# A two-batch attention and top-2 expert block: batch 1's routing steps spread differently over the expert tiles, its row copies on another engine

## The chip, the cores and the metric

The kernel runs on one core of a Trainium2 chip. The metric is the device time in microseconds (us) of one execution; the median of three runs is 558.4 us. A core has TensorE (PE; its weight loads are shown apart as PEld), VectorE (DVE), ScalarE (ACT), GpSimd (POOL) and SyncE (SP), each with its own instruction stream. Streams meet only at semaphores: an instruction raises one when it is done, another engine waits until it has reached a value.

## What is computed

The input x is 2 batches x 1024 tokens x 128 features, all float32.

```
x = x + attention(layernorm(x))   # 16 heads, latent kv and q, rotary part, causal softmax, W_o
x = x + moe(layernorm(x))
moe: probs = softmax(x @ router.T)            # 8 experts
     top_w, top_idx = top_k(probs, 2)
     y = sum over the 2 experts of w * down( silu(x @ gate) * (x @ up) )   # 128 -> 352 -> 128
```

The expert weights are not renormalised after the choice of two.

## The kernel before, in words

**Attention** runs first: 8 units of 4 heads (units 0 to 3 are batch 0, 4 to 7 batch 1), each in 8 steps of 6 places. In the last units, what batch 0 needs for its expert stage is threaded in by hand: output projection, normalisation, logits, the routing steps, the scatter of rows into slots. At about 430 us attention is over, and the **expert stage** begins.

**Slots.** Each batch's 2048 (token, expert) pairs are put into slots so that 128 slots in a row have one expert: 23 tiles a batch (TN), 46 in all. The routing computes for every pair its slot (slot_i) and for every tile its expert (tile_i). It is a chain of 32 small VectorE instructions, each waiting for the one before; the semaphore `route` counts them, and batch 1's are 33 to 64 (STEPS is 32). Step 2 makes the logits less their maximum, on which ScalarE does an exponential (`exps`); step 12 makes the second weight; step 17 is followed by a transposition on TensorE (`turn_choice`), step 19 by the rank product (`rank`); step 28 makes slot_i, step 32 tile_i. The steps are a Python generator (`mix`), and `beats(second, n)` issues the next n of batch 1's; its first 12 are the residual sum and the normalisation, those after them the routing. The dictionary MORE says how many are issued in which tile.

GpSimd then scatters the rows with indirect DMAs (`to_slots`, 16 for batch 1; a row is 128 values, the token's number and the weight, in the buffer xe1), SyncE loads them back by tiles (`load_slots`, the first load of batch 1 holds tiles 23 and 24), and GpSimd scatters each tile's result back to its tokens (`to_tokens`). Its stream has five `to_tokens`, then the 16 `to_slots` of batch 1, then the other 41 `to_tokens`. All its instructions go in that order.

**One tile** n passes the engines so, the products in three terms of high and low parts:

- TensorE `turn_in`, line 1659: transposes the rows into bank XB. ScalarE `x_high`, line 944: xh. VectorE `x_low`, line 1297: xl, bank minus xh.
- TensorE `expand`, lines 1667 to 1673: six products into GB (gate) and UB (up). ScalarE `silu`, line 950: sg. VectorE `hidden`, line 1305: hid.
- TensorE `turn_hidden`, line 1680: into bank HB (bank 6). ScalarE `turned`, lines 956 and 957: hT.
- TensorE `contract`, line 1688: into YB. VectorE `keep`, line 1310: ys, times the slot's weight.

The order in each stream is written out. TensorE in turn n: turn_in(n+2), the load of tile n+2's expert number from SBUF into a register (`expert`, a value_load, which the profile does not show), expand(n+1), turn_hidden(n), contract(n-1). turn_in(n+2) waits for xl of tile n+1, since both use XB. VectorE in turn n: x_low(n+2), hidden(n+1), keep(n-1), the routing steps of this turn. ScalarE in turn n: x_high(n+2), silu(n+1), turned(n).

**Where the two stages meet**, TensorE's stream is: the last products of attention with the values (`quad`, line 1487); `attended(2)`, the output projection of the first half of batch 1 (line 1513), between them; the loads of experts 0 and 1; turn_in(0); `turn_sums` (line 1496); turn_att(3); expand(0); turn_in(1); attended(3); `turn_x(2)` (line 1521), which turns normalised rows for the logits; and in turn 0 also turn_x(3) and `logits(1)` (line 1528). ScalarE copies what turn_x left (`turned_x`) to x2T1.

Of the kernel before, what the change touches and what calls it, by code (L numbers as in the profile page):

```python
# [11 lines left out]
I32 = mybir.dt.int32  # L12
# [4 lines left out]
P = 128  # L17
B, T, D = 2, 1024, 128
NT = B * T // P
TB = T // P  # L20
# [111 lines left out]
def block_kernel(nc, x, w_qkv, w_kdec, w_vdec, w_qdec, g_kv, w_kr, w_qr, cosT, sinT, w_o, router, gate_up, down,  # L132
# [7 lines left out]
    with ExitStack() as ctx:  # L140
# [457 lines left out]
        def _(pool):  # L598
# [127 lines left out]
            for d in range(KT):  # L726
                for j in (HG - 2, HG - 1):
                    clear(UNITS - 1, 1, j, d)

            for n in range(YSPLIT):  # L730
                to_tokens(n)
            for t in range(TB):
# [6 lines left out]
        def _(act):  # L739
# [105 lines left out]
            def turned_x(i):  # L845

                act.wait_ge(x_turned, i + 1)
                c = i % NC
                act.activation(x2T[i // NC][:, CH * c:CH * c + CH], (UB[1] if i == 2 else WK)[:, :],
                               ACT.Copy).then_inc(x2T_ok, 1)  # L850

            def root(i):
# [113 lines left out]
            for n in range(B * TN):  # L966
                if n + 2 < B * TN:
                    x_high(n + 2)
                if n == 0:
                    turned_x(3)  # L970
                if n + 1 < B * TN:
                    silu(n + 1)
                turned(n)
                if n == 1:
                    exps(1)

        @block.vector
        def _(dve):
# [330 lines left out]
                dve.wait_ge(y_full, n + 1)  # L1309
                dve.tensor_scalar(ys[:, n, :], YB[:, 0:D], xs_tile(n)[:, D + 1:ROW], None, ALU.mult).then_inc(y_ok, 1)  # L1310

            def copy_rows():

                dve.wait_ge(xn2_ok, 2 * TB)
                dve.tensor_copy(xe1[:, 1, :, 0:D], xe1[:, 0, :, 0:D]).then_inc(xe_ok, 1)
                dve.wait_ge(route, STEPS + 12)
                dve.tensor_copy(xe1[:, :, :, D + 1:ROW], w12[:, 1, :, :].rearrange("p k (t o) -> p k t o", o=1))\
                   .then_inc(xe_ok, 1)

            def combine(b, c, k):  # L1320

                y1 = (y1_a, y1_c)[b][:, KT * c:KT * c + KT, :]
# [11 lines left out]
            x_low(1)  # L1334
            beats(second, 6)
            hidden(0)
            MORE = {1: 2, 2: 8, 3: 7, 4: 2, 5: 9, 8: 4}
            for n in range(B * TN):
                if n + 2 < B * TN:
                    x_low(n + 2)  # L1340
                if n + 1 < B * TN:
                    hidden(n + 1)
                if n >= 1:
                    keep(n - 1)
                beats(second, MORE.get(n, 0))
                if n == 0:
                    for k in range(2):
                        dve.tensor_copy(xe1[:, k, :, D:D + 1].bitcast(I32), token[:, k, :, :]).then_inc(xe_ok, 1)
                if n == 4:
                    copy_rows()  # L1350
                if TN + 12 <= n < TN + 12 + 2 * NC:
                    combine(0, *divmod(n - TN - 12, 2))
            keep(B * TN - 1)
# [5 lines left out]
        def _(pe):  # L1359
# [147 lines left out]
            def attended(i):  # L1507

                pe.wait_ge(attT_ok, i + 1)
                pe.wait_ge(ld_wo, 32)  # L1510
                for t in range(KT):
                    q = CH * (i % NC) + P * t
                    mm = pe.matmul(WK[:, P * t:P * t + P], attT[i // NC][:, q:q + P], wo[:, :], start=True, stop=True)
                mm.then_inc(wo_done, 1)

            def turn_x(i):
                for t in range(KT):
                    m = KT * (i % NC) + t
                    pe.wait_ge(xn2_ok, KT * i + t + 1)
                    row = xe1[:, 0, m, 0:D] if i // NC else xe0[:, m, 0:D]  # L1520
                    tr = pe.transpose((UB[1] if i == 2 else WK)[:, P * t:P * t + P], row, ident[:, :])
                tr.then_inc(x_turned, 1)

            def logits(b):
# [113 lines left out]


            v = UNITS - 1  # L1640
            attended(2)
            quad(v, 1, 6)
            quad(v, 1, 7)
# [31 lines left out]
            def turn_hidden(n):  # L1675
                pe.wait_ge(hid_ok, n + 1)
                if n >= 1:
                    pe.wait_ge(ht_ok, 2 * n)
                for i in range(3):
                    tr = pe.transpose(HB[0:IT[i], P * i:P * i + P], hid[:, n % 2, P * i:P * i + IT[i]], ident[:, :])  # L1680
                tr.then_inc(ht_done, 1)
# [7 lines left out]
                                   dw[0:IT[i], bass.ds(e * (3 * D) + D * i, D)], start=(i == 0), stop=(i == 2))  # L1689
                mm.then_inc(y_full, 1)  # L1690

            def expert(n):
                b, m = divmod(n, TN)
                if m == 0:
                    pe.wait_ge(route, STEPS * b + STEPS)
                return pe.value_load(tile_i[0:1, b, m:m + 1], min_val=0, max_val=E - 1)

            experts = [expert(0), expert(1)]
            turn_in(0)
            pe.wait_ge(y1_ok, 3)  # L1700
            turn_sums(v, 1)
# [6 lines left out]
            for n in range(B * TN):  # L1708
                if n + 2 < B * TN:
                    turn_in(n + 2)  # L1710
                    experts.append(expert(n + 2))
                if n == 0:
                    pe.wait_ge(x2T_ok, 3)
                if n + 1 < B * TN:
                    expand(n + 1, experts[n + 1])
                if n == 0:
                    pe.wait_ge(y1_ok, 4)
                    turn_x(3)
                turn_hidden(n)
                if n >= 1:  # L1720
                    contract(n - 1, experts[n - 1])
                if n == 0:
                    logits(1)
                if n == 4:
                    turn_choice(1)
                if n == 5:
                    rank(1)
# [71 lines left out]
```

## Time and profile before

| | |
|---|---|
| runs | 564.37, 558.4, 558.3 us; median 558.4 |
| the profiled execution | 562.89 us, its span 561.1 |
| TensorE matmuls busy | 504.4 us, 90% of the span |
| VectorE | 378.4 us, 67% |
| ScalarE | 305.8 us, 55% |
| GpSimd | 251.6 us, 45% |
| mean granted TensorE clock | 0.93 |

The span runs from the first to the last instruction of the profiled execution. A busy TensorE is not one at its peak, since the ends of matmuls are modelled. The granted clock is a share of full speed: 1.00 is 2.4 GHz and 0.50 is 1.2 GHz. In a row of the timeline, "idle before" in brackets is how long the engine stood still ahead of the instruction, with what released it.

### The profile page before, as it was taken

Reading aid. Unit: us, or ns where it says so; the run is one execution under the profiler, and the core shown is the slowest. Engines: PE = TensorE matmul, PEld = TensorE weight load, DVE = VectorE, ACT = ScalarE, POOL = GpSimd, SP = SyncE. Lnnn points to the kernel's source line nnn. Section 1 sums busy time; section 2 is a strip of 40 time slices with the busy share of each in tenths; the row PEclk is TensorE's granted clock in tenths of the full one; section 3 lists DMA queues with packets and bytes.
Section 4 is the critical chain, followed back from the end, with each engine's and each line's share of the span. In section 5 each row is a group of like instructions: output and inputs, shape, how many; then the busy total and the mean of one; then the engine's idle time right before and its main releaser. Section 6 shows DMA issues by size and latency. Waiting matters only on the chain.

```text
span 561.1 us, 10165 instructions
## 1 busy us (share of the span) xinstructions
PE 504.4 (90%) x2770; PEld 310.0 (55%) x2770; DVE 378.4 (67%) x1083; ACT 305.8 (55%) x755; POOL 251.6 (45%) x428
## 2 busy tenths in 40 slices
PE   1999789999989999999979889999888889999990
PEld 1546345544544554544534544454343778999990
DVE  6351677778758878878847786887773566555652
ACT  2723143855844854854843584475585645666650
POOL 7334045336325436436415423635652036776541
PEclk9975575999989999999989999999999889999996
DMA  5059934733842763743750742375527001334113
GB/s 176 19 111 311 297 106 96 188 96 88 190 106 52 170 162 69 180 89 83 171 133 9 176 109 58 72 160 170 203 49 196 8 20 49 106 111 123 49 53 126
DMA packets 43462, 66.52 MB, mean 119 GB/s; under 512 B 14928, under 2 KB 27472, under 8 KB 43184
## 3 DMA queue, kind: packets, MB, share of 16 engines
q1 hardware_dynamic: 40400, 60.59, 42.1%
q0 software_dynamic: 2496, 5.15, 2.8%
q8 instruction: 25, 0.41, 0.3%
q14 instruction: 29, 0.24, 0.1%
q10 hardware_dynamic: 512, 0.13, 0.1%
HBM read 26.10 MB, written 16.99 MB: 77 GB/s over the span
## 4 chain that ended last, share of the span: by engine, by line
PE 69%; DVE 11%; DMA 6%; issue 5%; SPq 4%; ACT 3%; POOL 1%; ACTq 0%; DVEq 0%; POOLq 0%
PE bank L1452 14%; PE bank L1487 12%; PE bank L1473 11%; PE bank L1380 6%; PE bank L1688 5%; DVE m L1059 3%; DVE bank L1064 3%; PE bank L1680 3%; SPq L473 2%; PE bank L1384 2%; DMA stack<-mrow 2%; PE bank L1667 2%; DMA stack<-content 1%; PE bank L1673 1%; PE bank L1670 1%
## 5 line engine op out<-in xcount | busy, mean ns | idle before, releaser
L829 ACT ACTIVATE probs<-bank 128x512 f32<-128x512 f32 (+3 forms) x384 | 172.1, 492 | 136.2 <-PE bank L1473 134.2
L1452 PE MATMUL bank<-stack 120*128 120x512 f32 (+2 forms) x384 | 152.9, 409 | 11.5 <-DVE m L1064 5.5
L1473 PE MATMUL bank<-stack 121*128 121x512 f32 (+2 forms) x384 | 152.5, 427 | 5.5 <-DMA stack<-mrow 2.8
L696 POOL TENSOR_SCALAR_AFFINE_SELECT probs<-probs 128x128 f32<-128x128 f32 x256 | 73.2, 297 | 141.0 <-ACT probs L829 138.6
L1452 PEld LDWEIGHTS bank<-stack 120*128 120x128 f32 x384 | 75.4, 198 | 93.1 <-DVE m L1064 39.9
L1473 PEld LDWEIGHTS bank<-stack 121*128 121x128 f32 x384 | 72.0, 195 | 53.4 <-ACT probs L829 33.1
L1059 DVE TENSOR_REDUCE m<-bank 128x1 f32<-128x512 f32 x128 | 88.2, 689 | 18.6 <-PE bank L1452 17.9
L1064 DVE CUSTOM_DVE_ANT_0 bank<-bank,mask,m 128x128 f32<-128x128 f32 (+3 forms) x128 | 71.2, 556 | 19.8 <-PE bank L1452 10.4
L1064 DVE CUSTOM_DVE_ANT_0 bank<-bank,mask 128x128 f32<-128x128 f32 (+3 forms) x128 | 62.4, 505 | 29.4 <-PE bank L1452 28.3
L1487 PE MATMUL bank<-probs,vals 128*9 128x512 f32 (+3 forms) x768 | 80.0, 489 | 0.0
L1305 DVE TENSOR_TENSOR hid<-bank,sg 128x352 f32<-128x352 f32 x46 | 24.1, 524 | 33.0 <-ACT sg L950 30.5
L622 POOL TENSOR_TENSOR t<-t,t 128x512 f32<-128x512 f32 x32 | 40.9, 1279 | 3.4 <-DVE t L1012 3.3
L1688 PE MATMUL bank<-dw,hT 128*128 (+1 forms) x276 | 39.7, 281 | 0.7 <-DVE ys L1310 0.6
L1380 PE MATMUL bank<-xnT,wkr 128*128 128x512 f32 x64 | 35.5, 645 | 1.7 <-ACT r L843 1.1
L678 POOL DMA_INDIRECT slot_x<-xe,slot_i x32 | 31.8, 993 | 11.4 <-issue 7.7
L1064 DVE DVE_READ_ACCUMULATOR2_ANT m<- 128x1 f32 x256 | 36.3, 142 | 0.0
L1688 PEld LDWEIGHTS bank<-dw,hT 128*128 128x128 f32 (+1 forms) x276 | 35.6, 197 | 1.3 <-issue 1.3
L950 ACT ACTIVATE sg<-bank 128x352 f32<-128x352 f32 x46 | 21.4, 464 | 26.8 <-PE bank L1672 26.7
L629 POOL TENSOR_TENSOR rot_kl<-t,rot_kh 128x512 fp32r<-128x512 f32 x16 | 20.5, 1282 | 28.3 <-ACT rot_kh L778 28.3
L629 POOL TENSOR_TENSOR rot_ql<-t,rot_qh 128x512 fp32r<-128x512 f32 x16 | 20.5, 1280 | 26.3 <-ACT rot_qh L778 26.3
L1012 DVE TENSOR_TENSOR t<-bank,cos 128x512 f32<-128x512 f32 x32 | 22.1, 690 | 14.8 <-PE bank L1380 13.9
L686 POOL DMA_INDIRECT slot_y<-ys,xs_c x23 | 23.1, 1003 | 19.8 <-DVE ys L1310 18.2
(173 smaller groups left out, 714.0 us busy)
## 6 DMA issues: line engine op xcount, KB each, us to landing
stack<-rot_kh SPq DMA_DIRECT2D x64, 128.0 KB, 2.4
stack<-rot_qh SPq DMA_DIRECT2D x64, 128.0 KB, 2.4
stack<-content SPq DMA_DIRECT2D x16, 384.0 KB
stack<-rot_kl SPq DMA_DIRECT2D x32, 128.0 KB, 2.4
content<-probs SPq DMA_DIRECT2D x8, 512.0 KB, 5.3
stack<-rot_ql SPq DMA_DIRECT2D x32, 128.0 KB, 2.5
gu_in<-gate_up SPq DMA_DIRECT2D x8, 352.0 KB, 6.9
slot_x<-empty SPq DMA_DIRECT2D x4, 520.0 KB, 5.0
```

What stands on the lines that cost most here:

```text
L622: pool.tensor_tensor(out=t1[:, i % 3, :], in0=t1[:, i % 3, :], in1=t2[:, :], op=ALU.add).then_inc(s_ready, 1)
L629: pool.tensor_tensor(out=rot[a][1][:, CH * c:CH * c + CH], in0=t1[:, i % 3, :], in1=rot[a][0][:, CH * c:CH * c + CH].bitcast(F32), op=ALU. ...
L678: pool.indirect_dma_start(out=xs_d[b][:, :], out_offset=bass.IndirectOffsetOnAxis(ap=slot_i[:, b, n:n + 1], axis=0), in_=xe1[:, k, t, :] i ...
L696: pool.affine_select(out=tri_p, in_=tri_p, compare_op=ALU.is_ge, fill=0.0, base=0, pattern=[[1, P]], channel_multiplier=-1).then_inc(maske ...
L829: act.activation(probs[c][:, j, p_off(c, kt):p_off(c, kt) + width], ST[n % len(ST)][:, at:at + width], ACT.Exp, scale=SCALE).then_inc(exp_ ...
L1059: dve.tensor_reduce(m4[:, j, t:t + 1], MX[n % len(MX)][:, :], X, ALU.max).then_inc(mx_read, 1)
L1064: dve.tensor_tensor_reduce(at, at, mask[:, CH - width:CH], 1.0, m4[:, j, t:t + 1] if c else NEG, ALU.add, ALU.max, m4[:, j, t:t + 1]).then ...
L1380: mm = pe.matmul(dst[:, :], wkr[:, k, :], xnT[:, t], start=True, stop=True)
L1452: pe.matmul(MX[n % len(MX)][:, 0:width], qs[p][0:QK, j, q0:q0 + P], ks[p][0:QK, j, k0:k0 + width], start=True, stop=True).then_inc(mx_done, 1)
L1473: pe.matmul(ST[n % len(ST)][:, 0:width], ks[p][0:QK + 1, j, P * kt:P * kt + P], qs[p][0:QK + 1, j, q0:q0 + width], start=True, stop=True). ...
L1487: mm = pe.matmul(PV[32 * j:32 * j + VW, CH - width:CH], vals[:, TB * b + kt, HG * g + j, :], probs[c][:, j, p_off(c, kt):p_off(c, kt) + wi ...
L1688: mm = pe.matmul(YB[:, 0:D], hT[0:IT[i], n % 2, P * i:P * i + P], dw[0:IT[i], bass.ds(e * (3 * D) + D * i, D)], start=(i == 0), stop=(i == 2))
```

## The change

Four things. The 32 routing steps of batch 1 are issued 2, 5, 5, 5, 2, 5, 4 and 4 in turns 0 to 6 and 8, instead of 2, 8, 7, 2, 9 and 4 in turns 1 to 5 and 8. The four copies that fill xe1 (token numbers twice, the doubled rows, the weights) go from VectorE's stream to GpSimd's, ahead of the first `to_tokens`; there the copy of the weights waits for step 13 of the routing. The exponential of batch 1's logits moves from turn 1 to turn 0 of ScalarE. The rows turned by turn_x(2) go into bank 6 instead of bank 3, and so TensorE's wait for their copy stands before turn_hidden(0) instead of before expand(1). Along with these, the loads of the first two expert numbers move ahead of attended(2).

```diff
@@ gpsimd, ahead of the first to_tokens @@
+            for k in range(2):
+                pool.tensor_copy(xe1[:, k, :, D:D + 1].bitcast(I32), token[:, k, :, :]).then_inc(xe_ok, 1)
+            pool.wait_ge(xn2_ok, 2 * TB)
+            pool.tensor_copy(xe1[:, 1, :, 0:D], xe1[:, 0, :, 0:D]).then_inc(xe_ok, 1)
+            pool.wait_ge(route, STEPS + 13)
+            pool.tensor_copy(xe1[:, :, :, D + 1:ROW], w12[:, 1, :, :].rearrange("p k (t o) -> p k t o", o=1))\
+                .then_inc(xe_ok, 1)
@@ scalar @@
-                act.activation(x2T[i // NC][:, CH * c:CH * c + CH], (UB[1] if i == 2 else WK)[:, :],
+                act.activation(x2T[i // NC][:, CH * c:CH * c + CH], (HB if i == 2 else WK)[:, :],
...
-                if n == 1:
+                if n == 0:
                     exps(1)
@@ vector: copy_rows() and its call go, the token copies of turn 0 go @@
-            MORE = {1: 2, 2: 8, 3: 7, 4: 2, 5: 9, 8: 4}
+            MORE = {0: 2, 1: 5, 2: 5, 3: 5, 4: 2, 5: 5, 6: 4, 8: 4}
@@ tensor @@
-                    tr = pe.transpose((UB[1] if i == 2 else WK)[:, P * t:P * t + P], row, ident[:, :])
+                    tr = pe.transpose((HB if i == 2 else WK)[:, P * t:P * t + P], row, ident[:, :])
...
             v = UNITS - 1
+            experts = [expert(0), expert(1)]
             attended(2)
             quad(v, 1, 6)
             quad(v, 1, 7)
...
-            experts = [expert(0), expert(1)]
             turn_in(0)
...
-                if n == 0:
-                    pe.wait_ge(x2T_ok, 3)
                 if n + 1 < B * TN:
                     expand(n + 1, experts[n + 1])
                 if n == 0:
                     pe.wait_ge(y1_ok, 4)
                     turn_x(3)
+                    pe.wait_ge(x2T_ok, 3)
                 turn_hidden(n)
```

## Rows read from the trace of the kernel before

**Rows 1.** The page, part 4: the chain that ended last, shares by engine.
```profile
PE 69%; DVE 11%; DMA 6%; issue 5%; SPq 4%; ACT 3%; POOL 1%; ACTq 0%; DVEq 0%; POOLq 0%
```

**Rows 2.** Timeline (start us, us, engine, line, out<-in, count), TensorE, a settled tile.
```profile
476.31 0.28 PE L1659 MATMUL bank<-ident,xs_a 128*128 128x128 f32 x1
...
478.38 0.27 PE L1659 MATMUL bank<-ident,xs_a 128*128 128x128 f32 x1
```

**Rows 3.** Timeline, VectorE, the same tile.
```profile
475.91 0.53 DVE L1305 TENSOR_TENSOR hid<-bank,sg 128x352 f32<-128x352 f32 x1 [0.75 <-ACT sg L950]
...
476.52 0.35 DVE L1310 TENSOR_SCALAR ys<-bank,xs_a 128x128 f32<-128x128 f32 x1
```

**Rows 4.** Timeline, VectorE's xl and the expansion behind it, E(4).
```profile
449.49 0.29 DVE L1297 TENSOR_TENSOR xl<-bank,xh 128x128 fp32r<-128x128 f32 x1 [0.49 <-ACT xh L944]
...
450.68 0.19 PEld L1667 LDWEIGHTS bank<-gu_h,xh 128*128 128x128 f32 x1 [0.36 <-issue]
```

**Rows 5.** Timeline, VectorE in the routing tiles.
```profile
448.26 0.35 DVE L1310 TENSOR_SCALAR ys<-bank,xs_a 128x128 f32<-128x128 f32 x1 [1.14 <-PE bank L1688]
...
453.28 0.22 DVE L1160 TENSOR_TENSOR scr<-scr,tab 128x64 f32<-128x64 f32 x1
453.54 0.22 DVE L1163 TENSOR_REDUCE f<-scr 128x8 f32<-128x64 f32 x1
...
453.93 0.28 DVE L1297 TENSOR_TENSOR xl<-bank,xh 128x128 fp32r<-128x128 f32 x1
```

**Rows 6.** Timeline, TensorE in the routing tiles.
```profile
452.35 0.93 PE L1688 MATMUL bank<-dw,hT 128*128 x6
...
455.24 0.66 PE L1667 MATMUL bank<-gu_h,xh 128*128 x1 [0.57 <-ACT xh L944]
...
459.00 0.27 PE L1659 MATMUL bank<-ident,xs_a 128*128 128x128 f32 x1
...
461.54 0.43 PE L1542 MATMUL bank<-scr,tab 128*128 128x64 f32 x2
...
467.49 0.41 PE L1667 MATMUL bank<-gu_h,xh 128*128 x1
```

**Rows 7.** Windows: length, busy of PE, PEld, DVE, ACT, POOL; PEclk, DMA share, GB/s.
```profile
446.00:447.00 1.00, 1.00 (x7) 0.93 (x6) 0.40 (x1) 0.49 (x2) 0.00 (x0) 0.50 0.00 0
456.00:457.00 1.00, 1.00 (x5) 1.00 (x5) 0.72 (x4) 0.00 (x0) 0.15 (x1) 0.50 0.25 78
```

**Rows 8.** Timeline, TensorE and ScalarE, where attention and expert stage meet.
```profile
429.83 0.83 PE L1487 MATMUL bank<-probs,vals 128*9 128x384 f32 x8
...
432.59 0.60 ACT L837 ACTIVATE oT<-bank 128x512 f32<-128x512 f32 x1 [2.37 <-PE bank L1487]
...
433.54 0.32 PE L1659 MATMUL bank<-ident,xs_a 128*128 128x128 f32 x1 [1.02 <-issue]
...
433.70 0.63 PE L1496 MATMUL bank<-ident,oT 128*128 128x128 f32 x4
```

**Rows 9.** Timeline, ScalarE behind the exponential.
```profile
449.47 1.28 ACT L950 ACT_TABLE_LOAD   x1
...
450.77 0.46 ACT L950 ACTIVATE sg<-bank 128x352 f32<-128x352 f32 x1
```

**Rows 10.** Timeline, TensorE in turn 0: turn_x(3) and the logits.
```profile
440.67 1.01 PE L1521 MATMUL bank<-ident,xe 128*128 128x128 f32 x4 [0.55 <-DVE xe L1102]
...
442.78 1.85 PE L1528 MATMUL bank<-rw,x2T 128*128 128x8 f32 x16
```

**Rows 11.** GpSimd's adds; first slot scatter; tile 23's load (us to landing); its transpositions.
```profile
L622 POOL TENSOR_TENSOR t<-t,t 128x512 f32<-128x512 f32 x32 | 40.9, 1279 | 3.4 <-DVE t L1012 3.3
...
464.58 0.97 POOL L678 DMA_INDIRECT slot_x<-xe,slot_i  x1 [1.71 <-DVE slot_i L1228]
...
xs_c<-slot_x SPq DMA_DIRECT2D x1, 130.0 KB, 2.2
...
L1659 PE MATMUL bank<-ident,xs_c x23: 274/274/275, 495.0 to 541.5; 128*128 128x128 f32 x23
```

More of the change, by code:

```diff
@@ L1310, in keep @@
                 dve.tensor_scalar(ys[:, n, :], YB[:, 0:D], xs_tile(n)[:, D + 1:ROW], None, ALU.mult).then_inc(y_ok, 1)
[L1312 to L1318, printed above, removed]
             def combine(b, c, k):
@@ L1345, in _ @@
                 beats(second, MORE.get(n, 0))
-                if n == 0:
[L1347 to L1350, printed above, removed]
                 if TN + 12 <= n < TN + 12 + 2 * NC:
@@ L1640, in _, with expert @@
             v = UNITS - 1
+            def expert(n):
+                b, m = divmod(n, TN)
+                if m == 0:
+                    pe.wait_ge(route, STEPS * b + STEPS)
+                return pe.value_load(tile_i[0:1, b, m:m + 1], min_val=0, max_val=E - 1)
+            experts = [expert(0), expert(1)]
             attended(2)
@@ L1690, in contract @@
                 mm.then_inc(y_full, 1)
[L1692 to L1696, printed above, removed]
-            experts = [expert(0), expert(1)]
             turn_in(0)
@@ L1711, in _ @@
                     experts.append(expert(n + 2))
-                if n == 0:
-                    pe.wait_ge(x2T_ok, 3)
                 if n + 1 < B * TN:
```

## The prediction, made before the changed kernel had been run

> **What bounds the kernel now.** I read the chain of waits first: TensorE's matmuls are 69% of it, and no other engine comes near [rows 1]. The change touches only the last fifth of the span, so I went to the timeline of that stretch, engine by engine. Times are us from the span's start; E(k) is the start of tile k's expansion (the matmul of line 1667). What the reader should see there is that the expert tiles have two regimes.
>
> In the settled one, TensorE starts a tile's transposition at 476.31 and the next tile's at 478.38: 2.07 a tile, with no gap [rows 2]. VectorE is far from the bound: hid 0.53, ys 0.35 [rows 3] and xl 0.29 [rows 4] make 1.17, and with some 0.02 between instructions 1.2 of 2.07. That leaves about 0.8, three routing steps, since these follow each other at 0.26 (453.28, 453.54) [rows 5].
>
> In the other regime, tiles 1 to 8, the routing of batch 1 is mixed in, and E(4) = 450.68 to E(9) = 467.49 takes 16.81 [rows 4, 6]. The five tiles at the settled pitch and the rank product (461.54 is its second half; the whole takes about 0.75 of the array) would take 5 x 2.07 + 0.75 = 11.1. So 5.7 can be won there at most. It is lost in two ways.
>
> One is a round trip. The subtraction xl that begins at 449.49 ends at 449.78, and the expansion behind it starts at 450.68: 0.90 later, with nothing named as releaser but issue [rows 4]. Between them stand only the transposition that waits for xl and the load of an expert number into a TensorE register. When xl comes early, as in the settled tiles, this is hidden under the matmuls; when VectorE is late, TensorE idles for it. The burst of eight steps shows it: the contraction that begins at 452.35 lasts 0.93, xl begins only at 453.93 and E(5) is 455.24, so the array has little to do for two microseconds [rows 5, 6].
>
> The other is the clock. Behind that gap the granted clock is 0.50 (456 to 457), which is the level of 1.2 GHz, and once before, in tile 1 (446 to 447) [rows 7], and the tile from E(5) = 455.24 to the next transposition at 459.00 takes 3.76 [rows 6], where 2.03 is the full-clock time of the same work (2.07 less the transposition's 0.04 lead [rows 2]). That is 1.73 lost, in tile 5 alone.
>
> **The change part by part.**
>
> *Bursts of at most five.* The steps per tile go from 2, 8, 7, 2, 9, -, 4 (tiles 1, 2, 3, 4, 5, 6, 8) to 2, 5, 5, 5, 2, 5, 4, 4 (tiles 0 to 6, and 8); 32 both times. A tile with five steps costs VectorE 1.17 + 5 x 0.26 + 0.04 = 2.51, more than TensorE's 2.07. So I expect VectorE to set the pitch of those tiles, with xl late and the 0.90 exposed, but by much less than now. From the end of contraction 0 at 448.24 (ys starts at 448.26 [rows 5]): ys, five steps, xl and the round trip, 0.37 + 1.30 + 0.31 + 0.90 = 2.88, so E(4) = 451.12, which is 0.44 **later** than before, for the burst of tile 1 grew from two to five. Then E(5) = 453.63 and E(6) = 456.14, each one VectorE tile of 2.51. E(7) waits for the array and the rank product: 456.14 + 2.03 + 0.75 = 458.92. E(8): five steps behind the rank product, xl and the round trip, 458.92 + 1.30 + 0.31 + 0.90 = 461.43. E(9), behind a burst of four: 2.51 - 0.26 = 2.25, so 463.68. Before it was 467.49: **-3.8**. Of this 1.73 is the clock, if the gaps left (0.3 to 0.5 a tile) don't lower it. Tile 8's burst of four is the same in both.
>
> *Row copies from VectorE to GpSimd.* VectorE is rid of a 1024-column copy, one of 16 columns and two of 8, all in tiles 0 and 4. Tile 4's are part of why E(7) came late; in the sum above they are simply absent. On GpSimd the big copy is not shown anywhere: its nearest rows are 128x512 adds of 1279 ns [rows 11], so 1.3 to 2.6. It waits for batch 1's last normalised rows (about 441: turn_x reads them at 440.67 [rows 10]), and GpSimd has nothing else until the first ys. What is new is the wait for step 13 of the routing, ahead of the five row scatters of batch 0. It falls in tile 3's burst, near 454.0 in the new schedule; the five scatters, 1.27 apart, wait for ys of tile 4 in any case (near 458.7). They cost nothing, for nobody waits for them before the end of the batch. The 16 scatters into slots begin when step 28 is done: near 462.6 + 0.5, against 464.58 [rows 11]. Then tile 23's load, which lands in 2.2, is issued near 484.9 instead of 486.3 and is there at about 487; the transposition that needs it moves from 495.0 [rows 11] to about 491.8. The cover is 4.7; it hides this move whole.
>
> *The exponential in tile 0.* Two table loads of 1.28 either way [rows 9]; their place moves. The logits end at 442.78 + 1.85 = 444.63 [rows 10]; two steps, exp, the waiting copy xh, the table load and silu(2) give 444.63 + 0.57 + 0.28 + 0.28 + 1.28 + 0.46 = 447.5, and hid(2) 448.05. TensorE turns hid(2) only in tile 2, near 449.1. So 1.0 of cover, and I put it at nothing; without the cover (an array at full clock in tile 1, which would reach it near 447.5) 0.6 would show, out of the 1.7 that such a clock gives.
> Here silu starts at 450.77 and its table load ended at 449.47 + 1.28 = 450.75 [rows 9]: nothing but 0.02 lies between. The Trainium skill (ScalarE: Activation LUTs, What ACT_TABLE_LOAD costs) puts a drain of 1.38 on top of the load at every switch. By that rule hid(2) would come at about 450.4, 1.3 past its cover, and the sum would be 1.3 smaller. The trace disagrees, so I go by the trace.
>
> *Turned rows in bank 6.* E(1) no longer waits for ScalarE's copy. It wins nothing: the next thing on TensorE is turn_x(3), which sits idle 0.55 for VectorE's rows (440.67, [rows 10]), and the tile behind it waits for silu. TensorE only waits there longer.
>
> *The two register loads.* They stood behind the last attention products, and the transposition behind them starts at 433.54 after 1.02 of idle [rows 8]. With the loads gone TensorE waits for the copy oT, which ends at 433.19, so turn_sums starts at 433.22 and not 433.70: -0.48 [rows 8]. But now they stand ahead of the output projection of batch 1's first half, where the array has no gap: the products in front of it begin at 429.83 in the timeline, last 0.83, and it starts right behind them. How much shows there no row tells. From below nothing, if the sequencer is far enough ahead; from above two full round trips, 1.8. I take 1.02, what the same two loads show behind the same kind of products. Together **+0.5** (bounds -0.5 and +1.3), all of it on the path through normalise, the second projection and silu(0).
>
> **Sum:** -3.8 + 0.5 = **-3.3**. The profiled execution took 562.89 (span 561.1, 1.8 around it), so 559.6 for it. The median of the runs shown is 558.4, 4.5 below that execution; the difference lies in no stage I can name, and I take the gain off the median: **555.1**.
>
> **Rivals.**
> - *The clock gives nothing back* (chance 0.30). Either the medians' runs have no low stretch at tile 5, or one stays. For it: idle of 0.3 to 0.5 a tile goes on through tiles 4 to 8. Against it: what stood ahead of the low clock of tile 5 is the gap of the eight-step burst, and that goes. Gain 3.3 - 1.73 = 1.5, or, with one tile at 3.76 instead of 2.51, 2.0: 556.4 to 556.9. The Trainium skill (TensorE: Matmul & The Clock Gate, The HAM clock gate) says that the monitor's window runs free of the kernel; by that, executions of one kernel can differ in this, which one trace cannot show.
> - *Everything hides* (0.10). The register loads cost nothing ahead of the projection (-0.5 in place of +0.5), and tile 1, at the low clock before [rows 7], runs at the full one: at most 1.73 - 0.6 more. 3.3 + 1.0 + 1.1 = 5.4: 553.0.
> - *Slower: the low clock settles on the routing tiles* (0.07). Smaller but regular gaps in each of tiles 3 to 8 could hold the array at 1.2 GHz where one large gap cost it only one stretch. A tile then takes 3.76 against 2.51, +1.25 each; from the third such tile on, the 3.3 are gone. All five, and the rank product at twice its 0.75: +6.3 + 0.75 - 3.3 = +3.8, 562.2. Against it: a tile of 3.76 leaves VectorE's 2.51 behind, the gaps vanish, so the low clock ends itself; the transposition at 459.00 takes 0.27 again, as the one at 476.31 does [rows 2, 6].
> - *The gain is swallowed behind the stage* (0.03): tile 23's rows, or GpSimd's scatters at the end. It takes more than 4.7 of lateness at tile 23. 0: 558.4.
>
> **Numbers.** The forecast has 0.50. The range runs from 552.5 (everything hides) to 560: the cases with no clock gain and with the upper bound of the register loads (558.4 - 1.5 + 0.8 = 557.7), and the spread of the runs before, 558.3 to 564.4, of which a median of three can catch a part. About 2% is what a measurement of this kernel can tell from no change, 11 us here; no case reaches it, so within 2% has 0.95, faster 0.02, slower 0.03 for the disturbed clock.
>
> **What would show it.** E(4) near 451.6, E(9) near 464.2 (with the 0.5 of the prologue); tiles 3 to 6 at 2.5 apart with xl to E still 0.9; granted clock 1.00 from 450 to 465; silu(2) near 448 without TensorE waiting for its hid; an idle of about 1 ahead of line 1513's first product of the batch and none of note after the last line 1487 but for oT; slot scatters from about 463; tile 23's load some 4 ahead of its use; from E(9) on, pitch 2.07 unchanged. The forecast is wrong if the pitch of the five-step tiles is 2.9 or more, if a new low clock stands in tiles 2 to 8, or if TensorE waits in tile 2 for ScalarE.

## The result

The changed kernel's median is 555.29 us over 22 runs (550.70 to 559.83), that of the kernel before, on the same chips, 561.87 us over 22 (555.46 to 567.17). The ratio is 0.990, with a 95% interval of 0.988 to 0.993: a gain of 1%, under the 2% bound. In a second comparison (run after_again below) it is 0.994, interval 0.990 to 0.997.

The number to compare with the forecast is the difference. I forecast -3.3. The two medians are 6.6 apart; the ratio of the first comparison stands for -5.5 (interval -4.0 to -7.0), that of the second for -3.6 (-1.7 to -5.5). The ratios leave out the slow executions (over 1.5% above the fastest of their kernel); the profiled ones of old_bursts, loads_late and exp_turn1 below are of that kind, and are long ahead of the common instruction from which they are measured, which starts at 430.9 to 431.8 there. The predicted 555.1 lies so near the measured median because the gain was taken off 558.4, the median of three runs, while 22 runs have theirs 3.5 higher: that is luck.

### The profile after

The spans of the two profiled executions, 561.1 and 551.7, differ by 9.4, 6.2 of it where the two kernels run the same instructions: the last 384-wide attention product starts at 429.83 before [rows 8] and at 423.66 after. Spans and whole runs are therefore poor witnesses here. I measure from this product, the **anchor**, to the end of the span: 131.27 before, 128.04 after. This is called the stage below, and E(k) counted from the anchor is written e(k). Stage change of the profiled pair: **-3.2**.

Timeline of after, TensorE and ScalarE where the stages meet (start us, us, engine, line, ...), as [rows 8]:

```profile
423.66 0.83 PE L1481 MATMUL bank<-probs,vals 128*9 128x384 f32 x8
424.48 1.13 PE L1507 MATMUL bank<-wo,attT 128*128 128x128 f32 x8
...
426.44 0.60 ACT L844 ACTIVATE oT<-bank 128x512 f32<-128x512 f32 x1 [2.40 <-PE bank L1481]
...
427.18 0.63 PE L1490 MATMUL bank<-ident,oT 128*128 128x128 f32 x4 [0.55 <-ACT oT L844]
```

The register loads now stand between the first and the second line, and no idle is there: 423.66 + 0.83 is 424.49. The 1.02 of idle behind the last products is gone, and turn_sums waits for oT instead. It starts 3.52 after the anchor, against 3.87 before.

Turn 0, the logits, and the granted clock behind them, as [rows 10] and [rows 7]:

```profile
434.16 1.01 PE L1515 MATMUL bank<-ident,xe 128*128 128x128 f32 x4 [1.09 <-DVE xe L1109]
...
436.32 2.93 PE L1522 MATMUL bank<-rw,x2T 128*128 128x8 f32 x16
```

```profile
437.00:438.00 1.00, 1.00 (x6) 1.00 (x7) 0.00 (x0) 0.98 (x2) 0.00 (x0) 0.50 0.00 0
441.00:442.00 1.00, 1.00 (x7) 0.92 (x6) 0.00 (x0) 0.99 (x3) 0.00 (x0) 0.50 0.00 0
448.00:449.00 1.00, 0.87 (x6) 0.66 (x5) 0.85 (x5) 0.28 (x1) 0.27 (x1) 1.00 0.00 0
```

TensorE waits 1.09 for VectorE's rows where it waited 0.55: that is where the copy into bank 6 left its time, as said. The logits take 2.93 instead of 1.85. The third number from the end of a window's row is the granted clock: 0.50 at 437 and at 441, so 1.2 GHz holds through the logits and tile 1. At 448, in the tiles with five steps, it is 1.00; the second low stretch of before, [rows 7], has no counterpart.

The routing tiles, VectorE's ys and xl and the expansions, as [rows 4 to 6]:

```profile
443.28 0.35 DVE L1317 TENSOR_SCALAR ys<-bank,xs_a 128x128 f32<-128x128 f32 x1 [0.66 <-PE bank L1689]
...
444.69 0.28 DVE L1304 TENSOR_TENSOR xl<-bank,xh 128x128 fp32r<-128x128 f32 x1
...
445.61 0.35 DVE L1317 TENSOR_SCALAR ys<-bank,xs_a 128x128 f32<-128x128 f32 x1
...
445.87 0.43 PE L1668 MATMUL bank<-gu_h,xh 128*128 x1 [0.19 <-issue]
...
447.52 0.52 DVE L1312 TENSOR_TENSOR hid<-bank,sg 128x352 f32<-128x352 f32 x1 [0.20 <-issue]
...
448.33 0.43 PE L1668 MATMUL bank<-gu_h,xh 128*128 x1
...
450.75 0.42 PE L1668 MATMUL bank<-gu_h,xh 128*128 x1
...
453.60 0.41 PE L1668 MATMUL bank<-gu_h,xh 128*128 x1
...
456.12 0.42 PE L1668 MATMUL bank<-gu_h,xh 128*128 x1 [0.21 <-issue]
...
458.21 0.42 PE L1668 MATMUL bank<-gu_h,xh 128*128 x1
```

The expansions are E(4) to E(9). xl ends at 444.97 and E(4) follows 0.90 later. The tiles with five steps are 2.46 and 2.42 apart. VectorE alone needs less: where it waits for nothing, ys to ys is 2.33 (443.28 to 445.61). The next hid waits 0.20 for silu, which waits for TensorE's expansion, and that came 0.90 behind xl. So the two engines wait for each other in turn, and the 0.90 is a part of the pitch. E(4) to E(9) is 12.34 against 16.81. Behind E(9) little has changed: the rest takes 93.49 against 93.61, and the pitch settles at 2.07 again.

GpSimd and tile 23, as [rows 11]:

```profile
434.85 1.04 POOL L733 COPY xe<-xe 128x1024 f32<-128x1024 f32 x1 [10.16 <-DVE xe L1109]
...
457.39 0.97 POOL L678 DMA_INDIRECT slot_x<-xe,slot_i  x1 [2.22 <-DVE slot_i L1235]
```

```profile
xs_c<-slot_x SPq DMA_DIRECT2D x1, 130.0 KB, 2.3
```

```profile
L1660 PE MATMUL bank<-ident,xs_c x23: 274/274/275, 485.7 to 532.0; 128*128 128x128 f32 x23
...
L502 SPq DMA_DIRECT2D xs_c<-slot_x x4: 360/508/652, 478.8 to 480.3; - x4
```

The big copy takes 1.04. Tile 23's rows are asked for at 478.8, land in 2.3, and are first used at 485.7: 4.6 ahead, as forecast.

### The profile page after: what moved, and what is told of

Same layout as the page of the kernel before. It is cut to its first block, busy times and chain, and to the rows that moved or that the text cites. A ratio compares the mean times of both kernels' runs of the same rounds, so it can differ in the third digit from the quotient of the medians.

```text
span 551.7 us, 10165 instructions
## 1 busy us (share of the span) xinstructions
PE 497.5 (90%) x2770; PEld 306.1 (55%) x2770; DVE 376.7 (68%) x1079; ACT 305.5 (55%) x755; POOL 251.9 (46%) x432
## 4 chain that ended last, share of the span: by engine, by line
PE 71%; DVE 12%; DMA 6%; issue 5%; ACT 4%; SPq 2%; ACTq 0%; POOL 0%; DVEq 0%; POOLq 0%
PE bank L1446 14%; PE bank L1481 12%; PE bank L1467 11%; PE bank L1689 6%; PE bank L1374 5%; DVE m L1066 3%; DVE bank L1071 3%; PE bank L1681 3%; PE bank L1378 2%; PE bank L1668 2%; DMA stack<-content 1%; DMA stack<-mrow 1%; PE bank L1669 1%; PE bank L1674 1%; PE bank L1671 1%
## 5 line engine op out<-in xcount | busy, mean ns | idle before, releaser
L1446 PE MATMUL bank<-stack 120*128 120x512 f32 (+2 forms) x384 | 151.2, 404 | 13.5 <-DVE m L1071 6.1
L1467 PE MATMUL bank<-stack 121*128 121x512 f32 (+2 forms) x384 | 149.4, 418 | 3.1 <-ACT probs L836 2.3
L1446 PEld LDWEIGHTS bank<-stack 120*128 120x128 f32 x384 | 73.7, 194 | 96.4 <-DVE m L1071 40.2
L1467 PEld LDWEIGHTS bank<-stack 121*128 121x128 f32 x384 | 70.4, 190 | 49.2 <-ACT probs L836 32.8
```

The source lines that it names most:

```text
L1446: pe.matmul(MX[n % len(MX)][:, 0:width], qs[p][0:QK, j, q0:q0 + P], ks[p][0:QK, j, k0:k0 + width], start=True, stop=True).then_inc(mx_done, 1)
L1467: pe.matmul(ST[n % len(ST)][:, 0:width], ks[p][0:QK + 1, j, P * kt:P * kt + P], qs[p][0:QK + 1, j, q0:q0 + width], start=True, stop=True). ...
```

## The experiments

Each ran beside the kernel before on the same chip. A ratio is to the kernel before, with its 95% interval. The other columns are from one profiled execution each, in us: turn_sums and e(4) from the anchor, the logits' duration, E(4) to E(9), E(9) to the end, and the stage.

| kernel | turn_sums | logits | e(4) | E(4) to E(9) | E(9) to end | stage | ratio |
|---|---|---|---|---|---|---|---|
| before | 3.87 | 1.85 | 20.85 | 16.81 | 93.61 | 131.27 | 1 |
| after | 3.52 | 2.93 | 22.21 | 12.34 | 93.49 | 128.04 | 0.990 (0.988 to 0.993) |
| after_again | 3.51 | 1.85 | 20.86 | 12.35 | 93.51 | 126.72 | 0.994 (0.990 to 0.997) |
| bursts_exp | 3.86 | 2.53 | 23.63 | 12.53 | 93.66 | 129.82 | 0.994 (0.990 to 0.998) |
| old_bursts | 3.52 | 1.85 | 20.30 | 16.91 | 93.52 | 130.73 | 0.999 (0.994 to 1.003) |
| loads_late | 3.87 | 1.85 | 20.94 | 12.39 | 93.80 | 127.13 | 0.994 (0.990 to 0.998) |
| exp_turn1 | 3.52 | 3.26 | 23.15 | 12.48 | 93.56 | 129.19 | 0.996 (0.992 to 0.999) |
| copies_dve | 3.50 | 3.36 | 22.50 | 12.33 | 93.41 | 128.24 | 0.993 (0.990 to 0.996) |
| bank3 | 3.49 | 1.85 | 20.57 | 12.43 | 93.46 | 126.46 | 0.988 (0.983 to 0.994) |
| before_load_first | 3.87 | 1.85 | 20.49 | 15.06 | 92.56 | 128.11 | 0.993 (0.989 to 0.996) |
| load_first | 3.50 | 3.42 | 23.11 | 11.71 | 92.67 | 127.49 | 0.990 (0.985 to 0.994) |
| warm | 3.52 | 1.85 | 20.37 | 12.36 | 93.82 | 126.55 | 0.990 (0.986 to 0.994) |
| load_first_warm | 3.49 | 1.85 | 19.72 | 11.67 | 92.88 | 124.27 | 0.987 (0.982 to 0.992) |
| smoother | 3.51 | 1.85 | 19.55 | 11.42 | 92.28 | 123.25 | 0.986 (0.981 to 0.991) |

How to read it: the columns E(4) to E(9) and E(9) to the end agree within 0.4 between kernels that have the same bursts and load order, whatever the rest. e(4) and the stage also carry the low clock: logits of 2.5 or more lay under it; where they took 1.85 it came behind them, in tile 1, or not at all (the last three rows). A ratio is known to 0.3 to 0.6% only, so the ratios separate only the extremes.

### after_again: the changed kernel once more

> The changed kernel as it is, beside the others. Ratio to before 0.990. Open: whether the low clock stands on the logits of turn 0 again. If its place is set by the program, the logits take 2.9 us and tile 1's expansion runs at 1.2 GHz; if it moves from execution to execution, they may take 1.9 us.

The logits take 1.85, and the low clock comes behind them, in tile 1:

```profile
435.75 1.85 PE L1522 MATMUL bank<-rw,x2T 128*128 128x8 f32 x16
```

```profile
436.00:437.00 1.00, 1.00 (x11) 1.00 (x11) 0.26 (x1) 0.98 (x3) 0.00 (x0) 1.00 0.00 0
438.00:439.00 1.00, 1.00 (x5) 1.00 (x4) 0.41 (x2) 0.83 (x3) 0.00 (x0) 0.50 0.00 0
```

So its place is not set by the program. The ratio is 0.994 (0.990 to 0.997), where 0.990 was expected. E(4) is 1.35 earlier than in after, and the stage 1.3 shorter: one kernel, two executions. The stage gain of the change is 3.2 or 4.6, depending on it. Both are taken from the one profiled execution of before, in which the low clock lay in tile 1.

### bursts_exp and old_bursts: which part carries the gain

```diff
 # bursts_exp, on the kernel before
-            MORE = {1: 2, 2: 8, 3: 7, 4: 2, 5: 9, 8: 4}
+            MORE = {0: 2, 1: 5, 2: 5, 3: 5, 4: 2, 5: 5, 6: 4, 8: 4}
-                if n == 1:
+                if n == 0:
                     exps(1)
```

> The kernel before with two of the changes: the routing steps spread as after and the exponential in turn 0 (the steps of turn 1 need it); copies on VectorE, register loads and banks as before. Theory (the bursts carry the gain): E(4) to E(9) falls from 16.8 to 12.5 to 13.5 us (the copy of tile 4 adds up to 1.0), and the ratio to before is 0.991 to 0.994. Rival (the copies and the early register loads carry it): E(4) to E(9) stays above 15 us and the ratio is 0.997 or more.

```diff
 # old_bursts, on the changed kernel
-            MORE = {0: 2, 1: 5, 2: 5, 3: 5, 4: 2, 5: 5, 6: 4, 8: 4}
+            MORE = {1: 2, 2: 8, 3: 7, 4: 2, 5: 9, 8: 4}
-                if n == 0:
+                if n == 1:
                     exps(1)
```

> The changed kernel with the old spread of steps (2, 8, 7, 2, 9 and 4) and the exponential back in turn 1; copies on GpSimd, early register loads and bank 6 stay. Theory: these are worth 0.35 us (loads) plus up to 1 us (copies), ratio to before 0.997 to 1.000, E(4) to E(9) near 16 us with the gap of the eight-step burst still there. Rival: ratio 0.993 or less.

bursts_exp has E(4) to E(9) at 12.53, old_bursts at 16.91: the spread of the steps carries this stretch, all but 0.2 of it, and the rival falls. For old_bursts I had expected some 16, with up to 1 from the copies; they gave nothing. The stage of bursts_exp, 129.82, is long because the clock fell twice in that execution, first 5 to 6 behind the anchor and again in the logits (2.53).

old_bursts, timeline of the tile behind the eight steps, and the window in the next:

```profile
454.92 0.28 DVE L1304 TENSOR_TENSOR xl<-bank,xh 128x128 fp32r<-128x128 f32 x1
455.34 0.30 PE L1660 MATMUL bank<-ident,xs_a 128*128 128x128 f32 x1 [1.07 <-DVE xl L1304]
456.20 0.19 PEld L1668 LDWEIGHTS bank<-gu_h,xh 128*128 128x128 f32 x1 [0.75 <-issue]
```

```profile
458.00:459.00 1.00, 1.00 (x7) 0.99 (x6) 0.53 (x1) 0.53 (x3) 0.69 (x2) 0.50 0.20 66
```

That is tile 5 of before over again: 1.07 and 0.75 of idle, then 1.2 GHz. None of the other kernels here falls to it there.

### loads_late: the register loads back

```diff
-            experts = [expert(0), expert(1)]
             attended(2)
...
+            experts = [expert(0), expert(1)]
             turn_in(0)
```

> The changed kernel with the two register loads back behind the last attention products. Theory from the trace of after (the loads are hidden in their new place): about 1 us of idle is back ahead of the first transposition of the expert stage, turn_sums starts 0.3 to 0.5 us later, and the kernel is that much slower than after, ratio to before 0.991 to 0.992. The prediction's term (+0.5 for the move) expects the opposite: this kernel 0.5 us faster than after.

```profile
433.27 0.29 PE L1481 MATMUL bank<-probs,vals 128*9 128x128 f32 x4
434.58 0.32 PE L1659 MATMUL bank<-ident,xs_a 128*128 128x128 f32 x1 [1.02 <-issue]
```

The 1.02 is back to the hundredth, and turn_sums is 0.36 later than in after_again, whose low clock also lay in tile 1; the logits are 0.33 later. So the early loads bring these forward, and the prediction's +0.5 is refuted. How much of that reaches the end is not shown. E(4) is only 0.08 later than in after_again; the stage is 0.41 longer, but 0.29 of it lies behind E(9), where kernels of one kind differ by as much. The ratio, 0.994, is that of after_again beside it and not the 0.991 to 0.992 expected.

### exp_turn1: the exponential back

```diff
-                if n == 0:
+                if n == 1:
                     exps(1)
```

> The changed kernel with the exponential back in turn 1, the steps of turn 0 to 8 as changed. Step 3 (turn 1) now waits for the exponential behind turned(1) and its table load. Theory: xl of tile 4 comes 1.0 to 1.5 us later, so E(4), counted from the last 384-wide attention product (20.9 in the undisturbed run of after), moves to about 22, the rest keeps its 12.4 us; stage 1 us longer than after's 126.7 to 128.0. Rival (the place of the exponential is nothing to the time): E(4) stays at 20.9.

```profile
450.77 0.26 ACT L964 ACTIVATE hT<-bank 96x128 f32<-96x128 f32 x1
451.06 1.28 ACT L868 ACT_TABLE_LOAD   x1
452.35 0.26 ACT L868 ACTIVATE scr<-scr 128x64 f32<-128x64 f32 x1
452.64 0.22 DVE L1151 TENSOR_REDUCE sm<-scr 128x8 f32<-128x64 f32 x1 [0.57 <-ACT scr L868]
452.79 1.28 ACT L957 ACT_TABLE_LOAD   x1
...
454.96 0.43 PE L1668 MATMUL bank<-gu_h,xh 128*128 x1 [0.51 <-issue]
```

VectorE stands 0.57 for the exponential, and E(4) comes 3.41 behind E(3) (19.74) instead of 2.76 in both executions of after. So the move is worth 0.65, in the direction of the theory and below its 1.0 to 1.5. Its e(4) of 23.15 has the low clock of the logits (3.26) in it as well.

### copies_dve: the row copies back on VectorE

```diff
 # the four copies leave GpSimd's stream; in VectorE's:
+                if n == 0:
+                    for k in range(2):
+                        dve.tensor_copy(xe1[:, k, :, D:D + 1].bitcast(I32), token[:, k, :, :]).then_inc(xe_ok, 1)
+                if n == 4:
+                    copy_rows()
```

> The changed kernel with the row copies back on VectorE at their old places (turns 0 and 4). Theory: turn 4 has two steps only, the copy of 0.7 us makes xl of that tile late by less than the rank product covers; E(4) to E(9) stays 12.3 to 12.6 us and the ratio is that of after. Rival (taking the copies off VectorE is a part of the gain): E(4) to E(9) is 13.0 or more.

```profile
456.81 0.68 DVE L1315 COPY xe<-xe 128x1024 f32<-128x1024 f32 x1
457.41 0.17 DVE L1317 COPY xe<-w 128x16 f32<-128x16 f32 x1
457.48 0.28 DVE L1297 TENSOR_TENSOR xl<-bank,xh 128x128 fp32r<-128x128 f32 x1
```

E(4) to E(9) is 12.33. With two steps in that turn the copy fits under the rank product. The move to GpSimd shows no gain in this stretch.

### bank3: the turned rows back in bank 3

```diff
-(HB if i == 2 else WK)
+(UB[1] if i == 2 else WK)
...
+                if n == 0:
+                    pe.wait_ge(x2T_ok, 3)
                 if n + 1 < B * TN:
                     expand(n + 1, experts[n + 1])
...
                     turn_x(3)
-                    pe.wait_ge(x2T_ok, 3)
```

> The changed kernel with the rows turned by turn_x(2) back in bank 3, and TensorE's wait for their copy ahead of expand(1). Theory: E(1) comes 0.3 to 0.9 us later and nothing behind it moves, since turn_x(3) waits for VectorE's rows; logits still at 12.7 us from the anchor (the last 384-wide attention product), ratio as after. Rival (bank 6 is a part of the gain): the logits come 0.3 us or more later.

```profile
431.94 0.42 PE L1668 MATMUL bank<-gu_h,xh 128*128 x1 [0.66 <-ACT x2T L856]
...
433.71 1.01 PE L1515 MATMUL bank<-ident,xe 128*128 128x128 f32 x4 [0.55 <-DVE xe L1109]
```

The 0.66 ahead of E(1) returns and 0.54 of the wait ahead of turn_x(3) goes; the logits start at 12.58 from the anchor, in after at 12.66. Bank 6 is worth nothing.

### load_first and before_load_first: the register load ahead of turn_in

```diff
 # the same edit on the changed kernel and on the kernel before
                 if n + 2 < B * TN:
+                    experts.append(expert(n + 2))
                     turn_in(n + 2)
-                    experts.append(expert(n + 2))
```

> The changed kernel with the register load of tile n+2's expert ahead of turn_in(n+2) instead of behind it, so it no longer waits for xl. Theory A (the 0.90 us between xl and the expansion is the load's round trip): with a late xl the expansion starts 0.2 to 0.3 us behind it; the stall at tile 8's burst (0.6 us in the tail from E(9) on, 93.5 us) goes too; stage 0.8 to 1.5 us shorter than after. Theory B (VectorE's 2.5 us a tile sets the pitch anyway): the gap closes but the tiles with five steps stay at 2.4 to 2.5 apart, so the gain is at most 0.5 there plus the 0.6. Rival C (the 0.9 is the transposition's own way through the array and ScalarE): nothing changes.

> The kernel before with the register load ahead of turn_in, nothing else. Theory (a late xl costs 0.6 us less at every burst when the load is out of its way): the stalls behind the bursts of turns 2, 5 and 8 shrink by 0.6 each; E(4) to E(9) falls from 16.8 to 15.0 to 16.0 us, the tail from E(9) on from 93.6 to 93.0; the low clock at tile 5 may stay or go. Rival (VectorE's time alone sets it): E(4) to E(9) stays within 0.5 us of 16.8.

load_first, a tile with five steps:

```profile
453.82 0.28 DVE L1304 TENSOR_TENSOR xl<-bank,xh 128x128 fp32r<-128x128 f32 x1
...
454.27 0.28 PE L1660 MATMUL bank<-ident,xs_a 128*128 128x128 f32 x1
...
454.47 0.42 PE L1668 MATMUL bank<-gu_h,xh 128*128 x1
```

xl ends at 454.10 and the expansion starts at 454.47: 0.37 instead of 0.90. One reordered line takes half a microsecond out of a late xl, so 0.53 of the 0.90 is the load's and 0.37 is left; rival C is refuted. But the tiles with five steps are still 2.25 and 2.48 apart, against 2.46 and 2.42: there VectorE's own time sets most of the pitch (theory B). The gain falls on the single bursts of turns 5 and 8: E(7) to E(8) goes from 2.52 to 2.07, and the rest from E(9) on loses 0.8. The stage, 127.49, does not show these gains in full, since the low clock lasted 10 us in this execution, from 12 behind the anchor to 22, against 7 in after.

before_load_first, the tile behind the eight steps:

```profile
449.97 0.28 DVE L1297 TENSOR_TENSOR xl<-bank,xh 128x128 fp32r<-128x128 f32 x1
...
450.40 0.30 PE L1659 MATMUL bank<-ident,xs_a 128*128 128x128 f32 x1 [1.08 <-DVE xl L1297]
...
450.63 0.42 PE L1667 MATMUL bank<-gu_h,xh 128*128 x1
...
453.65 0.42 PE L1667 MATMUL bank<-gu_h,xh 128*128 x1
```

The 1.08 of waiting for xl stays, the 0.6 behind it is gone, and this time no low clock follows. E(4) to E(9) is 15.06, at the lower end of what was expected, the tail 92.56, the stage 128.11. So one moved line gives the kernel before 3.2 in this execution, as much as the whole change gave in the first profiled pair. About 0.8 of it is the low clock that did not come, which one execution can't promise: E(5) to E(6), behind seven steps, is 3.02 here at full clock and 3.79 before. It is not 1.73, since at full clock the seven steps and not TensorE's 2.03 set this tile. (The load order differs too, so 0.8 is an estimate.)

### warm, load_first_warm, smoother

```diff
 # warm, on the changed kernel, turn 0 of TensorE
+                    for _ in range(8):
+                        pe.transpose(YB[:, 0:P], ident[:, :], ident[:, :])
                     pe.wait_ge(y1_ok, 4)
                     turn_x(3)
+                    for _ in range(6):
+                        pe.transpose(YB[:, 0:P], ident[:, :], ident[:, :])
```

> The changed kernel with 14 idle transpositions of the identity into bank 5 on TensorE in turn 0, where it waits for VectorE and ScalarE (8 ahead of turn_x(3), 6 behind). Their output is not used. Theory (the low clock of turns 0 to 2 comes from TensorE's idle between the attention products and the logits): the granted clock stays at 1.00 through the logits and tile 1, stage 1.2 to 1.7 us shorter. Rival (the clock follows something else, or transpositions don't keep it): low clock as before, and the stage up to 0.5 us longer where the idle work delays the logits.

```profile
444.00:445.00 1.00, 1.00 (x12) 1.00 (x10) 0.52 (x1) 0.77 (x3) 0.00 (x0) 1.00 0.00 0
447.00:448.00 1.00, 1.00 (x10) 0.85 (x8) 0.16 (x1) 1.00 (x1) 0.00 (x0) 1.00 0.00 0
```

```profile
446.85 1.28 ACT L957 ACT_TABLE_LOAD   x1
...
448.06 0.42 PE L1668 MATMUL bank<-gu_h,xh 128*128 x1
448.15 0.46 ACT L957 ACTIVATE sg<-bank 128x352 f32<-128x352 f32 x1
...
451.72 0.42 PE L1668 MATMUL bank<-gu_h,xh 128*128 x1 [0.52 <-ACT xh L951]
```

The clock stays at 1.00 from the anchor to E(9), as the theory has it, and e(3) is 16.71 against after_again's 18.10. But the stage is only 0.2 shorter than after_again's, not the 1.2 to 1.7 expected, and the rest from E(9) on is 0.3 longer. E(4) is 3.66 behind E(3) instead of 2.76: silu(2) starts at 448.15, when its table load is done, and VectorE, which has to wait for it, comes late with five steps and xl. In after_again silu(2) starts at the same place, 16.80 behind the anchor, and TensorE, at the low clock, reached E(3) only at 18.10. So the low clock had covered the exponential's table loads; without it they show.

> The changed kernel with both: register load ahead of turn_in, 14 idle transpositions in turn 0. Expected from the two alone: no low clock in turns 0 to 2, E(4) to E(9) 11.7 us, tail 92.7, E(4) at about 19.8 from the anchor; stage 124.3 us against 126.6 to 128.0 of after, ratio to before 0.986 to 0.989. If the low clock comes back elsewhere, 126.

As expected from the two alone: 124.27, no low clock.

```diff
 # smoother, on load_first_warm
-            MORE = {0: 2, 1: 5, 2: 5, 3: 5, 4: 2, 5: 5, 6: 4, 8: 4}
+            MORE = {0: 2, 1: 3, 2: 4, 3: 4, 4: 4, 5: 2, 6: 5, 7: 4, 9: 4}
-                if n == 4:
+                if n == 5:
                     turn_choice(1)
-                if n == 5:
+                if n == 6:
                     rank(1)
```

> As load_first_warm, and the steps spread as 2, 3, 4, 4, 4, 2, 5, 4, 4 over turns 0 to 7 and 9, with turn_choice in turn 5 and rank in turn 6. Theory (VectorE's 1.2 + 0.26 a step against TensorE's 2.07 sets the tiles' pitch): tiles with four steps 2.25 apart, E(4) to E(10) 0.5 to 1.0 us shorter than in load_first_warm; the slot scatters begin one tile later and tile 23's load still lands 2 us or more ahead of its use. Rival (tile 23 waits for its rows): the gain is given back there, with idle ahead of the first transposition that reads xs_c.

```profile
L1660 PE MATMUL bank<-ident,xs_c x23: 274/274/275, 482.8 to 528.5; 128*128 128x128 f32 x23
...
L502 SPq DMA_DIRECT2D xs_c<-slot_x x4: 360/488/710, 479.2 to 480.7; - x4
```

Another 1.0 off: 123.25, of it 0.4 between E(4) and E(10), 0.2 ahead and 0.4 behind. With four steps the tiles are at the settled pitch (E(4) to E(6): 2.09 and 2.09, where I had expected 2.25), but E(4) to E(10) gains only 0.4, less than the 0.5 to 1.0 expected. Tile 23's rows, asked for at 479.2 and landed 2.1 later, are there 1.5 ahead of their use, not the 2 expected; of the cover of 4.6 a third is left. This is the fastest kernel here, 8.0 below before by the stage and 3.5 to 4.8 below after. By whole runs it beats before (0.986, 0.981 to 0.991); its interval overlaps after's.

## Why the prediction was right, and where not

**Bursts of at most five (-3.8 forecast).** Right in the main and nearly in size. E(4) to E(9) was worked out as 12.56 and is 12.34. The 2.51 a tile was put down to VectorE alone and came out as 2.44; VectorE's own time is 2.33, since a step starts a little before ys ends (443.55 against 443.63), and the rest is its wait for TensorE. From the start of the first ys (443.28) to E(4) I had 2.86, measured 2.59. In after_again, whose low clock lay in tile 1 as before's did, e(9) is 33.21 against 37.66: -4.5. All of that lies between E(4) and E(9), for e(4) is 20.86 against 20.85: from the logits to E(4) the larger burst costs 0.3 (0.44 forecast), and the logits come 0.3 earlier. So the bursts, with the exponential, are worth -4.2. Two further witnesses: old_bursts keeps 16.91, bursts_exp reaches 12.53. One reading was wrong: tile 4's copies are no part of why E(7) came late. Before, the array works without a gap up to E(7) at 461.85, and copies_dve has the copies and 12.33.

**The 1.73 of the clock at tile 5.** The low stretch went as forecast in all kernels with five steps at most, in one profiled execution each. Its price was wrong: 1.73 compares the tile with one without steps. With its seven steps it takes 3.02 at full clock (before_load_first), so the clock is about 0.8 of the gain, and the steps are the rest. That idle brings it is supported by old_bursts, where idle and low clock come back together, and by warm, where filled idle keeps 1.00. It is no law: before_load_first has a wait of 1.08 at this place and no low clock.

**The round trip of 0.90.** Right in the main: load_first shows that 0.53 of it is the register load's. What I had not asked is whether it must lie on the path; a reordered line takes it off.

**The register loads (+0.5 forecast).** Wrong. This term failed, by taking the nearest row at face value: the 1.02 behind the last products was put ahead of the projection. There no idle shows at all; the lower bound (-0.5) was the nearer end. That the sequencer is far enough ahead of the array there to have both loads done is how I explain it; no run measured how far. Measured -0.36 at turn_sums (loads_late against after_again) and -0.3 at the logits; at the end of the stage it is not resolved.

**The first low clock.** I held it fixed in tile 1. It lay on the logits too in after, copies_dve, exp_turn1 and load_first, which costs 1.1 to 1.6 there, and 0.7 in bursts_exp. In the first profiled pair this (+1.3) cancels the failed term (0.8 off) and the undersized bursts (0.4), and -3.2 looks like the forecast's -3.3. That match is luck; the change is worth 3.2 to 4.6 in the stage.

**Copies, bank 6: nothing.** Right, as far as one profiled execution each of copies_dve and bank3 shows. The bound for the big copy on GpSimd, 1.3 to 2.6, missed: it takes 1.04.

**The exponential.** Put at nothing; it is worth 0.65 with the new bursts (exp_turn1). The price that I gave for a lost cover, 0.6, shows in warm, where 0.9 comes back between E(3) and E(4). The rule of the Trainium skill (ScalarE: Activation LUTs, What ACT_TABLE_LOAD costs), a drain of 1.38 on top of each load, is not borne out by the rows of exp_turn1 either. The copy ahead of the load ends at 451.03 and the load starts at 451.06; it ends at 452.34, and the exponential starts at 452.35. There is no 1.38 on either side.

**The rivals.** "The clock gives nothing back" and "slower" did not happen in any profiled execution, though the clock gave back less than I had priced. "Everything hides" was half right: the loads did hide. Tile 23 had its 4.6.

**What stays open.** The stage accounts for 3.2 to 4.6; the first comparison's ratio says 5.5 (4.0 to 7.0), the second 3.6 (1.7 to 5.5). Both intervals contain 4.6. Whether anything of the change acts outside the stage was not shown: up to the anchor the instructions are the same, yet the anchor lies between 423.1 and 431.8 in the 14 profiled executions, and with one execution each this scatter can't be told from an effect.

## What to carry to other kernels

When small work is threaded between the tiles of a pipeline, compute what the helping engine has left in one tile (here 2.07 - 1.2, three steps of 0.26) and spread it at or just over that rate; a burst costs its excess, plus every latency that hangs behind it in order, plus what the idle does to the clock. Look for instructions that stand behind a wait without needing what it waits for: moving one register load gave the kernel before 3.2 in one execution (0.8 of it the clock), as much as the whole change in one pair. And where runs scatter by more than the effect, compare the stage from a common instruction on, and look at the clock of both traces before the difference is explained.

## What the runs showed of the hardware

- Where xl came late, with a register load behind the transposition that waits for it, 0.90 went by from the end of xl to the next expansion (449.78 to 450.68 before, 444.97 to 445.87 after); with the load moved ahead, 0.37 (454.10 to 454.47, load_first). So about 0.5 is the load's. Two of them behind the 0.83 of products ahead of the projection showed as nothing, behind the last products as 1.02.
- In two executions of one program the low clock began at different places (logits or tile 1), and the stage differed by 1.3.
- With fourteen transpositions of the identity in turn 0, of no use to the result, the clock held at 1.00 from the anchor to E(9) in all three kernels that had them, in one execution each; in all eleven others it fell to 0.50 on the logits or in tile 1.
- ScalarE's table load took 1.28, and the function behind it started 0.01 to 0.02 after its end (450.77 before, 452.35 in exp_turn1).
- A 128x1024 float32 copy takes 1.04 on GpSimd and 0.68 on VectorE.
